# Half-row matmuls in two turns beside the attention scores, with ones beside the values

## The edit

The values get [v | ones | v] in 192 columns for each 128 keys, so that one matmul of 128 columns gives both a head's output and its sum of exps. Every value matmul takes 64 of the 128 keys: in turn 0 head 0 takes the upper rows and head 1 the lower, in turn 1 the other way round, and each head has a PSUM bank of its own. Two steps' values are done in one turn behind the scores of one step and in the other turn behind the next. Queries, projection and statistics beside attention are cut by rows in the same way, with a semaphore between the turns (`follow`). `weights`, `pair_sum` and their buffers go, a ninth buffer of exps (`PT`) comes, and scores are made one step at a time. Part of the statistics moves into the next unit, and for the last full block behind the last step. In the first four units queries are whole 128x128 matmuls.

```diff
+    kvt = nc.alloc_sbuf_tensor("kvt", [128, NKC * 192], BF16).ap()
...
-            def weights(n):
-                if n >= 8 and n % 8 == 0:
-                    e.wait_ge(v_den, n // 8)
-                if added(n):
-                    e.wait_ge(v_pr, sums_to(n))
-                    tiles = [PR[n % NR]]
-                else:
-                    e.wait_ge(a_exp, 2 * n + 2)
-                    tiles = [PT[2 * n % NP], PT[(2 * n + 1) % NP]]
-                for P in tiles:
-                    for hd in (0, 1):
-                        m = e.matmul(UD[hd * 64:hd * 64 + 64, :], ones, P[:, hd * 512:(hd + 1) * 512],
-                                     start=(n % 8 == 0), stop=(n % 8 == 7))
-                m.then_inc(p_den, 1)
...
+            def values(lo, hi, turn):
+                for s in range(lo, hi):
+                    u, kc = s // NKC, s % NKC
+                    first, last = kc == 0 and turn == 0, kc == NKC - 1 and turn == 1
+                    if turn == 0:
+                        e.wait_ge(a_exp, s + 1)
+                        if u == 0:
+                            e.wait_ge(v_kvt, kc // 4 + 1)
+                        elif kc == 0:
+                            e.wait_ge(v_uev, 2 * u)
+                        if s == lo and s > 0:
+                            e.wait_ge(p_pv, s)
+                    elif s == lo:
+                        e.wait_ge(p_half, hi)
+                    for r in (0, 1):
+                        hd = (r + turn) % 2
+                        m = e.matmul((UA, UB)[hd], kvt[ROWS[r], kc * 192 + hd * 64:kc * 192 + hd * 64 + 128],
+                                     PT[s % NP][ROWS[r], hd * 512:(hd + 1) * 512], start=first, stop=last)
+                    m.then_inc((p_half, p_pv)[turn], 1)
...
+            def attend(u, h):
+                s = u * NKC + h
+                scores(s)
+                if h in (0, 1, 2) and u > 0:
+                    values(s - 4 + h % 2, s - 2 + h % 2, 1 - h % 2)
+                if h in (5, 6):
+                    values(u * NKC, u * NKC + 4, 1 - h % 2)
+                if h > 6:
+                    values(s - 4 + h % 2, s - 2 + h % 2, 1 - h % 2)
+            turns = 0
+            def follow():
+                if turns > 0:
+                    e.wait_ge(p_turn, turns)
...
+            def query_rows(u, c, turn):
+                rows = ROWS[turn]
+                qb, p = u // NPAIR, u % NPAIR
+                m = e.matmul(M0, wat[rows, p * 1024 + c * 128:p * 1024 + (c + 1) * 128], xh_at(c, qb)[rows, :],
+                             start=(c == 0 and turn == 0), stop=(c == NCH - 1 and turn == 1))
+                if c == NCH - 1 and turn == 1:
+                    m.then_inc(p_qp, 1)
+                return m
...
+            def project_rows(tb, o, p, turn):
+                rows = ROWS[1 - turn]
+                at = p * 1024 + o * 128
+                e.wait_ge(v_u, 2 * (NPAIR * tb + p + 1))
+                m = e.matmul(M1, msb[rows, at:at + 128], UT[tb % 2][p][rows, :],
+                             start=(p == 0 and turn == 0), stop=(p == NPAIR - 1 and turn == 1))
+                if p == NPAIR - 1 and turn == 1:
                     m.then_inc(p_wo, 1)
+                return m
...
+                    if h == 0 and p in (1, 2):
+                        follow()
+                        project_rows(tb, 3 * p - 3, 2, turn)
+                        project_rows(tb, 3 * p - 3, 3, turn)
+                    o = (0, 1, 4, 6)[p]
+                    if h == 3:
+                        e.wait_ge(v_qp, u + 1)
+                        e.wait_ge(v_wo, w + o)
+                    if h in (3, 4):
+                        follow()
+                        for i in range(NPAIR):
+                            if turn == 0 and u + 1 < NU:
+                                query_rows(u + 1, i, turn)
+                            m = project_rows(tb, o, i, turn)
+                            if turn == 1 and u + 1 < NU:
+                                m = query_rows(u + 1, i, turn)
+                        if h == 3 or u + 1 < NU:
+                            m.then_inc(p_turn, 1)
+                            turns += 1
+                    if h == 7:
+                        e.wait_ge(v_wo, w + o + 1)
+                    if 7 <= h <= 10:
+                        follow()
+                        for q in ((h - 7) // 2 * 2, (h - 7) // 2 * 2 + 1):
+                            if turn == 0 and u + 1 < NU:
+                                query_rows(u + 1, 4 + q, turn)
+                            m = project_rows(tb, o + 1, q, turn)
+                            if turn == 1 and u + 1 < NU:
+                                m = query_rows(u + 1, 4 + q, turn)
+                        if h < 10:
+                            m.then_inc(p_turn, 1)
+                            turns += 1
+                    if p == 1 and h == 13:
+                        e.wait_ge(v_wo, w + 3)
+                    if p == 1 and h in (13, 14, 15):
+                        follow()
+                        project_rows(tb, 3, (h - 13) // 2 * 2, turn)
+                        project_rows(tb, 3, (h - 13) // 2 * 2 + 1, turn).then_inc(p_turn, 1)
...
+                    if p == 3 and h in (13, 14, 15):
+                        follow()
+                        for c in ((h - 13) // 2 * 2, (h - 13) // 2 * 2 + 1):
+                            if turn == 0:
+                                mean_sq_rows(tb, c, turn)
+                                m = mean_rows(tb, c, turn)
+                            else:
+                                mean_rows(tb, c, turn)
+                                m = mean_sq_rows(tb, c, turn)
...
+                        if 7 <= h <= 14:
+                            follow()
+                            c = (h - 7) // 2 * 2
+                            query_rows(u + 1, c, turn)
+                            m = query_rows(u + 1, c + 1, turn)
+                        if h == 13:
+                            e.wait_ge(v_mean, tb)
+                        if h in (13, 14):
+                            project_rows(tb, 0, 0, turn)
+                            m = project_rows(tb, 0, 1, turn)
+                        if h == 15:
+                            follow()
+                            project_rows(tb, 0, 2, turn)
+                            m = project_rows(tb, 0, 3, turn)
+                        if 7 <= h:
+                            m.then_inc(p_turn, 1)
+                            turns += 1
+                        continue
...
+            tb = NTB - 2
+            values(NSTEP - 4, NSTEP - 2, 1)
+            follow()
+            for c in (2, 3):
+                mean_rows(tb, c, 1)
+                m = mean_sq_rows(tb, c, 1)
+            m.then_inc(p_turn, 1)
+            turns += 1
+            values(NSTEP - 2, NSTEP, 0)
+            follow()
+            for c in range(4, NCH):
+                mean_sq_rows(tb, c, 0)
+                m = mean_rows(tb, c, 0)
+            m.then_inc(p_turn, 1)
+            turns += 1
+            values(NSTEP - 2, NSTEP, 1)
+            follow()
+            for c in range(4, NCH):
+                mean_rows(tb, c, 1)
+                mean_sq_rows(tb, c, 1)
+            for n in range(4):
...
                 if s >= NP:
                     e.wait_ge(p_pv, s - NP + 1)
-                    n = (s - NP) // 2
-                    if added(n):
-                        e.wait_ge(v_pr, sums_to(n))
-                    else:
-                        e.wait_ge(p_den, n + 1)
                 e.activation(PT[s % NP], PS[s % 2], AF.Exp, scale=SC_ATTN).then_inc(a_exp, 1)
...
+                dst = kvt[:, tb * 768:(tb + 1) * 768].rearrange("p (k r c) -> p k r c", r=3, c=64)[:, :, 0:3:2, :]
+                M = UB if tb == 0 else M0
+                src = M[:, 0:256].rearrange("p (k c) -> p k c", c=64).unsqueeze(2).broadcast_to([128, 4, 2, 64])
+                e.tensor_copy(dst, src).then_inc(v_kvt, 1)
...
-            def pair_sum(n):
-                e.wait_ge(a_exp, 2 * n + 2)
-                if n >= NR:
-                    e.wait_ge(p_den, n - NR + 1)
-                e.tensor_add(PR[n % NR], PT[2 * n % NP], PT[(2 * n + 1) % NP]).then_inc(v_pr, 1)
...
             def sums(u):
 
                 e.wait_ge(p_pv, (u + 1) * NKC)
                 if u > 0:
-                    e.wait_ge(v_u, u)
-                e.tensor_copy(UEV, UV).then_inc(v_uev, 1)
+                    e.wait_ge(v_u, 2 * u)
+                e.tensor_copy(UEV[0], UA).then_inc(v_uev, 1)
+                e.tensor_copy(UEV[1], UB).then_inc(v_uev, 1)
 
             def weight_sums(u):
-                e.wait_ge(p_den, (u + 1) * 8)
-                if u > 0:
-                    e.wait_ge(v_rden, 2 * u)
-                e.tensor_copy(DEN, UD).then_inc(v_den, 1)
-            def one_over(u, half):
-                e.wait_ge(v_den, u + 1)
+                e.wait_ge(v_uev, 2 * u + 2)
                 if u >= 2 * NPAIR - 1 and u % NPAIR == NPAIR - 1:
```

(189 more changed lines are left out.)

86 lines of the change are left out of this document (14 added, 72 removed).

## The computation

```python
x = x + attention(layernorm(x))   # 8 heads of 256, keys and values from a latent of rank 64
x = x + ffn(layernorm(x))         # hidden 3072, int weights / 127, silu(gate) * up
# attention: kv = x @ Wkv_down.T (64 wide); k, v = kv @ Wk_up.T, kv @ Wv_up.T
# softmax(q k^T / 16) v, then @ Wo.T;  D = 1024, T = 2048
```

## Baseline

| | |
|---|---|
| time, median of 3 | 861.92 us |
| the profiled execution | 861.34 us, its span 859.7 us (core 2) |
| TensorE busy over the span | 811.8 us (94%) |
| ScalarE busy | 328.7 us (38%) |
| VectorE busy | 364.3 us (42%) |
| exps (L605) | 256, from 31.4 to 342.2 us |
| granted TensorE clock of core 2 | 0.992 |

### Its profile

The page is one execution under the profiler, slowest core; times in us unless marked ns, Lnnn a source line. Parts: engine busy times, 40 slices in busy tenths (PEclk is TensorE's granted clock), DMA queues, the critical chain, the costliest instruction groups (busy, mean ns, idle before and its releaser), DMA issues.

```text
span 859.7 us, 14073 instructions; the slowest of 8 cores (855.4 to 859.7 us)
## 1 busy us (share of the span) xinstructions
PE 811.8 (94%) x4660; PEld 348.8 (41%) x4660; DVE 364.3 (42%) x450; ACT 328.7 (38%) x388; POOL 99.6 (12%) x152
## 2 busy tenths in 40 slices
PE   7788899998999898999999999999999999999998
PEld 3333333333333333444444444444444444444443
DVE  2476666777777876744211122222222111212222
ACT  1367788888888887323111110000111111110000
POOL 8000001220330133020100000000300000000000
PEclk9799999999999999999999999999999999999999
DMA  8999923000000003037523131000662231001223
GB/s 119 159 170 206 223 94 99 2 2 2 2 1 2 1 2 50 2 49 126 79 42 48 28 49 25 1 1 1 96 100 34 40 49 27 1 0 50 98 105 141
DMA packets 25763, 49.93 MB, mean 58 GB/s; under 512 B 1760, under 2 KB 5856, under 8 KB 25696
## 3 DMA queue, kind: packets, MB, share of 16 engines
q0 software_dynamic: 17264, 32.25, 24.5%
q1 hardware_dynamic: 8432, 16.78, 5.8%
HBM read 72.88 MB, written 8.39 MB: 95 GB/s over the span
## 4 chain that ended last, share of the span: by engine, by line
PE 80%; ACT 7%; issue 6%; DVE 3%; DMA 2%; POOL 0%; ACTq 0%; DVEq 0%; POOLq 0%
PE pm L571 19%; PE ps L525 13%; PE ps L530 13%; ACT att L605 7%; PE pu L525 6%; PE pu L530 6%; PE ps L351 6%; PE pu L366 5%; PE pm L393 3%; PE pm L338 3%; PE pu L383 2%; DMA xr<-wq 2%; PE pm L254 2%; DVE xh L667 1%; PE pm L306 1%
## 5 line engine op out<-in xcount | busy, mean ns | idle before, releaser
L605 ACT ACTIVATE att<-ps 128x1024 bf16<-128x1024 f32 x256 | 246.1, 1023 | 61.4 <-PE ps L351 59.8
L571 PE MATMUL pm<-hid,att 128*128 128x512 bf16 x768 | 166.1, 379 | 2.4 <-DVE hid L860 2.4
L632 ACT ACTIVATE kva<-ps 128x512 bf16<-128x512 f32 x64 | 38.1, 597 | 249.2 <-PE ps L525 249.2
L351 PE MATMUL ps<-att,kva 64*128 64x512 bf16 x512 | 93.2, 386 | 25.7 <-ACT att L605 21.5
L571 PEld LDWEIGHTS pm<-hid,att 128*128 128x128 bf16 x768 | 75.0, 98 | 93.5 <-issue 3.4
L860 DVE SCALAR_TENSOR_TENSOR hid<-ps,kva 128x512 bf16<-128x512 f32 x64 | 44.1, 691 | 159.9 <-PE ps L530 159.9
L892 DVE TENSOR_TENSOR xr<-pm,xr 128x512 f32<-128x512 f32 x64 | 44.3, 691 | 124.3 <-PE pm L571 124.3
L366 PE MATMUL pu<-att,kvt 128*64 128x512 bf16 x512 | 77.6, 393 | 0.2 <-ACT att L605 0.2
L351 PEld LDWEIGHTS ps<-att,kva 64*128 64x128 bf16 x512 | 27.0, 93 | 101.5 <-issue 100.5
L743 DVE TENSOR_TENSOR pr<-att 128x1024 bf16<-128x1024 bf16 x65 | 50.3, 775 | 29.9 <-ACT att L605 29.0
L525 PE MATMUL ps<-xh,wgu 128*128 128x512 bf16 x256 | 60.5, 379 | 0.0
(11 more groups left out here) (99 smaller groups left out, 717.7 us busy)
## 6 DMA issues: line engine op xcount, KB each, us to landing
xr<-x SPq DMA_DIRECT2D x4, 2048.0 KB, 17.9
out<-xr SPq DMA_DIRECT2D x7, 1024.0 KB, 4.5
att<-wd POOLq DMA_DIRECT2D x24, 256.0 KB, 12.6
xh<-x POOLq DMA_DIRECT2D x4, 1024.0 KB, 26.3
xr<-wq POOLq DMA_DIRECT2D x8, 512.0 KB, 42.6
hid<-wo POOLq DMA_DIRECT2D x8, 512.0 KB, 68.4
wgu<-wg POOLq DMA_DIRECT2D x12, 256.0 KB, 4.9
wgu<-wu POOLq DMA_DIRECT2D x12, 256.0 KB, 5.6
```

The lines of the kernel that those rows point to most:

```text
L351: m = e.matmul(PS[s % 2][:, hd * 512:(hd + 1) * 512], kva[hd * 64:hd * 64 + 64, kc * 128:(kc + 1) * 128], QP[u % 2][hd * 64:hd * 64 + 64, ...
L571: m = e.matmul((M0, M1)[i % 2], WD[:, c * 1024 + o * 128:c * 1024 + (o + 1) * 128], hid_at(c, tb), start=(c == 0), stop=(c == NHALF - 1))
L605: e.activation(PT[s % NP], PS[s % 2], AF.Exp, scale=SC_ATTN).then_inc(a_exp, 1)
L632: e.activation(SILU[n % 4], GU[n % 3][0], AF.Silu, scale=INV127).then_inc(a_silu, 1)
```

## Measured

New time over old: 0.9889, so faster.

The changed kernel takes 851.69 us (median of 4 runs, 851.40 to 852.03) where the kernel before takes 861.92 us (median of its 3 fast runs; a fourth, 944.21 us, is a slow one and is left out, as slow runs are below). The ratio is 0.9889 with an interval of 0.9875 to 0.9903: faster by 1.1%, some 10 us. 848 us were forecast; a change within 2% had been given the largest chance, 0.45.

What follows compares the result with a forecast made beforehand. TensorE and ScalarE were taken to bound the kernel together through the two score buffers. From 861.92 us, -17 us for the inner steps, +4 for statistics and about -1 for the early units gave 848 us, range 833 to 868.

Steps and rivals of the forecast that it cites:

- That TensorE and ScalarE hold each other up through two score buffers, and that the finer order frees them: Between 150 and 340 us: ScalarE waited 25.1 us for scores, scores 15.9 us for exps; one score tile a step helps.
- That a change between row and column matmuls costs 0.09 us: On TensorE, where scores by rows meet work by columns: some 0.09 us each, 16 a unit before, nearly none after.
- 1.03 us a step in the twelve units, -17 us: Inner units: a step falls from 1.118 us to 1.03 through the finer order; 192 steps times 0.09 give -17 us.
- That queries without projection beside them can't pair: Inner units on TensorE: such query halves can't pair, so about 71 slots a unit instead of 62, 0.98 us a step.
- That VectorE's adds lie off the path: On VectorE: the adds go with the change, but lie off the path; no gain in time was counted for them.
- +4 us for statistics behind the last step: At the end of attention: statistics moved behind the last step cost 4 us.
- The other side, half matmuls that drain TensorE by 0.15 us a step: Strongest counter-case: waits between turns drain TensorE, a step takes 1.18 us, the kernel about 876 us; no chance of its own.

## Afterwards

### Why the prediction was right, and which term was off

The forecast was 848 us with a range of 833 to 868, and 851.7 us were measured: direction and cause right, the main term nearly twice too large (17 us forecast, 9.3 measured). That the sum still came within 4 us is in part luck: the end of attention was charged 4 us and cost 0.8.

The main cause of the measured gain is that scores are made one step at a time: with that alone, and column matmuls, the kernel takes 856.7 us, with half-row matmuls too 851.7 us. Half-row matmuls without it take 864.5 us, more than before. Four kernels show it; in the twelve units beside the projection they differ in the order of the scores and in the form of the matmuls (the column kernel with one step at a time also begins the queries of two units of a block a step later; the half-row kernels also have the ones beside the values, a ninth buffer of exps and the moved statistics, which no run takes apart):

| | scores of two steps at once | scores of one step at a time |
|---|---|---|
| column matmuls, adds on VectorE | 861.9 us (before) | 856.7 us |
| half-row matmuls, no adds | 864.5 us | 851.7 us (the change) |

In those units alone: 215.7, 210.4, 218.8 and 206.4 us, by rows of the table. The order is worth 5.3 us with the column matmuls and 12.4 us with the half-row ones, part of which are waits of a turn for the one just before it. The half-row matmuls lose 3.1 us in the old order and win 4.0 us in the new one. There column matmuls pay about 0.10 us at every change between rows and columns, twice a step, and some 1.1 us of the 4.0 are VectorE's adds (the half-row kernel with the adds back, the late ones behind the residual add, takes 207.5 us in these units). That the rest of the 4.0 us is what the changes cost, less what the half-row forms add in matmuls, is argued from the timelines and not measured by a run of its own. The early units and what follows the last exp move by 1 us or less, -1.0 and +0.8.

- **That TensorE and ScalarE hold each other up through two score buffers, and that the finer order frees them**: right. The scores' waits for exps fall from 15.9 to 1.7 us between 150 and 340 us, ScalarE's waits for scores from 25.1 to 11.6 us. With two score tiles at once put back they are 9.9 and 26.0 us.
- **That a change between row and column matmuls costs 0.09 us**: right as a price: with column matmuls and the scores of one step at a time, a pair that follows scores starts 0.32 us behind them, where pairs of one kind stand 0.215 us apart. The Trainium skill's page "TensorEngine Tiling (Array Packing)" says under "Tiling Modes", "Key Properties" that changing the tiling mode drains TensorE; this trace agrees, with some 0.10 us each.
- **1.03 us a step in the twelve units, -17 us**: this is the term that was off. It came out at 1.075 us (206.4 / 192), so -9.3 us. The forecast counted TensorE's work in slots, the time of a pair of matmuls, gave a full step five or six of them, 1.1 to 1.3 us, and let light steps of three slots pay the rest back, the same in every unit. Full steps without a wait do take 1.08 us, and light ones 0.90 to 0.92, ScalarE's own pace. But the four units of a block differ: over the three blocks the second, third and fourth units gain 3.2, 3.3 and 3.0 us against the kernel before, and the first units gain nothing (53.6 us before, 53.7 after). The third units, which have neither statistics nor projection in steps 13 to 15, take 16.5 to 16.8 us, 1.04 us a step. The first units of the last two blocks take 18.8 us where the kernel before had 18.1: they took statistics over, whose turns make step 3 last 1.32 and 1.43 us and step 4 1.55 and 1.52 us, and ScalarE's two instructions for the norm stretch one step to 2.16 us, as before. These two units hold 4.6 of the 8.7 us by which the twelve lie above 1.03 us a step; the second units hold 1.7 and the fourth 2.3. In all units there are also waits that the count of slots left out. In steps 4, 6 and 7 of the second to fourth units the distance between exps is 1.28 to 1.36, 1.19 and 1.20 to 1.38 us: there a turn follows its predecessor with one pair of scores between them, and TensorE waits for its own first turn (the second turn starts 0.56 or 0.33 us behind the scores, not 0.215). Step 3, with 1.19 to 1.35 us, starts its turn 0.34 us or more behind the scores with no turn shortly before it; why is open. Above 1.08 us a step these four make about 0.7 us a unit. This split is read from the trace; no run took the statistics or the waits between turns away.
- **That queries without projection beside them can't pair**: wrong. With whole 128x128 queries there the kernel took 852.4 us, and the three units were 0.2 to 0.6 us longer, not 1 us shorter. In the changed kernel the next scores start 0.24 to 0.30 us behind the first of two such query halves, not 0.43: the half on the other rows doesn't wait for the second query half.
- **That VectorE's adds lie off the path**: right as to their work, wrong as a general statement. With the adds put back, the late ones behind the residual add, the kernel took 853.4 us, 1.1 us more in the twelve units. With them ahead of the residual add, which must release the bank that the projection and statistics write next, it took 858.7 us: TensorE waited 4.5 us there between 150 and 330 us.
- **+4 us for statistics behind the last step**: +0.8 us. The first gate matmul starts 3.9 us behind the last exp's end (0.5 before), as forecast; but the sums of exps that stood between the first gates have gone (0.77 us), and the eight row blocks of the last projection take 1.73 us each as whole matmuls instead of 1.85 as column halves, 1.0 us in all, neither of which was counted. That leaves some 0.9 us of the difference open.
- **The other side, half matmuls that drain TensorE by 0.15 us a step**: the waits are there, but in three steps of sixteen, each of which comes out 0.1 to 0.3 us above its 1.08 us, so well under 0.15 us a step; a further one, 0.34 us behind the scores of step 12, is hidden in a light step of 0.92 us.

What stays open: how much of the waits between turns can be had back by setting the turns further apart, and how much by moving the statistics out of the first units.

### What to carry to other kernels

Where two engines share two buffers, compare their waits for each other in the stretch, not their busy shares: if both wait, finer steps can help though no work goes away. A finer order multiplies the changes between kinds of matmul, so price a change first (here 0.10 us) and see whether bringing the work of the stretch to one kind is worth the matmuls it adds (here it won 4.0 us in the finer order and lost 3.1 us in the coarse one). And ask of every instruction on an idle engine not how long it takes but what stands behind it in its queue: the same six adds cost about 2 us or 7, by their place.

### What the runs showed of the hardware

- Two half matmuls on the same rows cost less than two pairs of matmuls (0.43 us): the following scores start 0.24 to 0.30 us behind the first, since the other rows start their next half beside the second one (201.61 and 201.64 us).
- A turn that waits for TensorE's own last one starts later than the 0.215 us between pairs of one kind: at 249 us the last matmul of the first turn has a modelled end of 249.20 us (248.82 + 0.38), and the second turn starts at 249.45 us, 0.25 us later. The Trainium skill's page "TensorEngine Tiling (Array Packing)" says under "Restrictions and Gotchas", "Gotcha 1: PSUM Pressure" that different row tiles cannot access one PSUM bank at the same time and that software must see to it; no run here lets them, and a wait between turns is how this kernel sees to it.
- VectorE's instructions of 128x4096 for the norm and GpSimd's of 128x512 seem not to run at the same time here: the one that starts second lasts nearly as much longer as it would have to wait (0.84 of 0.98 us, and 1.86 of 2.00). With the adds ahead of the residual, each of VectorE's four starts 0.26 us behind a GpSimd instruction of 1.24 us and takes 3.12 us, on all eight cores. In the changed kernel VectorE starts first and takes 2.28 us, and the GpSimd cast that starts 0.28 us behind it takes 2.47 us instead of 0.61. With the same adds behind the residual the two don't overlap, and VectorE takes 2.28 us. These instructions stand behind the residual add, so that they don't lengthen its wait for the add ahead of it.
